# Tokens in three loads, both weight products ahead of the centring, positions ahead of the large pack, values between landmark sums

## The chip, the cores and the metric

The kernel runs on all 8 cores of one Trainium2 chip. Each core computes one of the 8 batches of the output; the statistics of the first normalisation run over all 8 batches, so each core projects all of them itself. There is no communication between cores. The metric is the device time in microseconds (us) of the slowest core: 164.57 us is the median of 3 runs (163.39 to 180.25).

## The reference

```python
def _L0_tok_ref(x, W, b):                       # x: 8 x 375 x 23
    windows = jnp.stack([x[:, i:i + L] for i in range(5)], axis=2)      # L = 371
    h = relu(einsum('blk,ok->blo', windows.reshape(B, L, 115), W) + b)
    return (h - mean(h, axis=(0, 1))) * rsqrt(var(h, axis=(0, 1)) + 1e-5)

h = _L0_tok_ref(x, W, b)                        # 8 x 371 x 128
z = _layernorm(h)
h = h + (z + nystrom_attention(layer_norm(z, ln_g, ln_b), ...))         # two calls, the first one's output x2 is kept
h = h + ffn(_layernorm(h))                      # distances to 128 positions, softmax, value_weight 128 x 128 x 128, out_W

# nystrom_attention, 8 heads of 64, 64 landmarks:
q_l, k_l = landmark means of q, k               # means over 6 neighbouring tokens
attn1, attn2, attn3 = softmax(q k_l), softmax(q_l k_l), softmax(q_l k)
out = attn1 @ pinv(attn2) @ (attn3 @ v) + depthwise_conv(v, 33 taps)    # pinv: 6 iterations, scaled by a maximum over all 8 batches
```

## The kernel before, in words

A core holds all 8 batches with its own batch first. Of the other seven it needs only the statistics and the landmarks (for the maximum that scales the pseudo-inverse). Everything is float32; a batch is 371 tokens in 3 tiles of 126. Each engine's instructions stand in an order written out by hand, and semaphores join the engines. PSUM is 8 banks of 128 x 512.

The front, up to the landmark keys (some 30 us), is what the change touches. The line numbers are those of the kernel before.

- **Loads** (L272 to L278, SyncE, one hardware queue): `win`, the windowed tokens, in five loads (`XLOADS`) of 1, 1, 2, 2 and 2 batches, 185.5 KB a batch; then `wqkt` (512 KB, query and key weights), `pack_b` (identity, centring matrix, landmark selection), `pack_c` (1152 KB: value and output weights, convolution bands), `pack_d` (128 KB: positions, output weight), `rows`. ScalarE loads `pack_a` (token weights). GpSimd waits for `pack_b` and then issues the 1 MB loads of the value weight, `v_hi`, six at once; the last two wait until the tokens and all four weight products have been used (`g_mm` 4), since they overwrite them.
- **Token projection** (L300): TensorE multiplies one batch into one bank; ScalarE evacuates it with ReLU into `ht` (L720), VectorE takes its statistics (L1068). After the eighth batch: aggregate (L1070), root (L729), reciprocal (L1072), then the normalisation of `ht` in place, five batches on VectorE (L1078), three on ScalarE (L734).
- **Weight products** (`head_products`, L306): products of the query and key weights of each head, 16 matmuls each. The key half goes to banks 0 and 1 right after the projection; the query half goes to banks 4 and 5 after the centring. ScalarE keeps them (L725: `head_products_kept(0)` to `(3)`).
- **Centring** (L323): per batch three products with the centring matrix into bank (b + 2) % 8; ScalarE evacuates them to `d` (L747), VectorE squares them with a sum, three a batch (L1103, semaphore `var`). `factor_roots(g)` (L742, ScalarE) waits for four more batches' `var`; `folded(g)` (L1090, L1093, VectorE) makes of it the landmark matrices. After batch 3's squares VectorE makes `yn`, the core's own normalised tokens (L1109 to L1114). Ahead of the first square it waits for `pack_d` and prepares the positions (L1082, L1083).
- **Turns and sums**: `ht` and `yn` turned (L329, L336), the positions' squared lengths summed (L333), ScalarE makes `y` (L759). Then, by TensorE's order: landmark sums of group 0 (L346), values 0 (L359), landmarks 0 turned (L353), values 1, landmark sums 1, values 2, landmarks 1 turned. ScalarE keeps sums (L764) and values (L769), VectorE forms `landmarks` (L1127), `p2row` (L1133) and `h` (L1137).
- **Then**: convolution of head pair 0 (L377; waits for all three values), `landmark_keys` (L391), the core's own scores (L415), landmark scores (L398). ScalarE loads the exponential's table (L780) when all values are kept, evacuates the convolution (L784), negates four chunks (L808) and keeps its share of the landmark keys (L788). Behind come the pseudo-inverse, the attention, and from some 86 us on the feed-forward product (L669 to L671).

The two lines that order the squares and the positions before:

```python
            dve.wait_ge(s["ld_d"], 16)
            dve.tensor_scalar(pos_t2[:], pos_t, -2.0, None, ALU.mult).then_inc(s["pos_sq"], 1)
            dve.tensor_tensor(possq[:], pos_t, pos_t, ALU.mult).then_inc(s["pos_sq"], 1)
```

Of the kernel before, what the change touches and what calls it, by code (L numbers as in the profile page):

```python
# [22 lines left out]
P = 128  # L23
# [35 lines left out]
XLOADS = (slice(0, 1), slice(1, 2), slice(2, 4), slice(4, 6), slice(6, 8))  # L59
# [13 lines left out]
def audio_tower(nc, win_in, pack_a_in, pack_b_in, pack_c_in, pack_d_in, wqkt_in, rows_in, vw, out):  # L73
    with ExitStack() as ctx:
# [137 lines left out]
        ld_x0 ld_x1 ld_x2 ld_x3 ld_x4 ld_a ld_b ld_c ld_d ld_qk ld_rows consts pads ones_set warm_set zero_inv betas eyes_set pos_sq  # L212
# [58 lines left out]
        def _(sp):  # L271
# [3 lines left out]
            sp.dma_start(pack_b[:], pack_b_in).then_inc(s["ld_b"], 16)  # L275
            sp.dma_start(pack_c[:], pack_c_in).then_inc(s["ld_c"], 16)
            sp.dma_start(pack_d[:], pack_d_in).then_inc(s["ld_d"], 16)
# [10 lines left out]
        def _(pe):  # L288
# [24 lines left out]
            head_products(0, PAIRS, 0)  # L313


            pe.wait_ge(s["ld_b"], 16)
            for b in range(B):
                k = (b + 2) % 8
                pe.wait_ge(s["hn_a" if b % 2 and b < 6 else "hn_v"], b // 2 + 1 + (b == 7))
                if b >= 6:  # L320
                    pe.wait_ge(s["g_evac"], b - 5)
# [5 lines left out]
            pe.wait_ge(s["d_evac"], 2)  # L327
            for i in range(TILES):
                t = pe.transpose(bank[3][R, cols(i)], ht[:, 0, tile(i)], ident)  # L329
            t.then_inc(s["plain_mm"], 1)  # L330
            pe.wait_ge(s["pos_sq"], 2)
            pe.wait_ge(s["ones_set"], 1)
            pe.matmul(bank[3][:, TILES * P:], ones[:], possq[:], start=True, stop=True).then_inc(s["p2_mm"], 1)  # L333
            pe.wait_ge(s["yn_done"], 1)
            for i in range(TILES):
                t = pe.transpose(bank[2][:, tile(i)], yn[R, i, :], ident[R, R])  # L336
            t.then_inc(s["yt_mm"], 1)

# [17 lines left out]
            def values(i, k, freed):  # L356

                pe.wait_ge(s["d_evac"], freed)
                pe.matmul(bank[k][R, :], y[:, tile(i)], wv, start=True, stop=True).then_inc(s["v_mm"], 1)  # L359

            head_products(4, 0, PAIRS)
            pe.wait_ge(s["d_evac"], 8)
            landmark_sums(0, 1)
            pe.wait_ge(s["ld_c"], 16)
            pe.wait_ge(s["y_evac"], 1)
            values(0, 6, 5)
            landmarks_turned(0, 1)
            values(1, 7, 6)
            landmark_sums(1, 2)
            values(2, 0, 7)  # L370
# [35 lines left out]
            for p in range(PAIRS):  # L406
                if p == 3:
                    pe.wait_ge(s["conv_evac"], 1)
# [10 lines left out]
            pe.wait_ge(s["h_sum"], 1)  # L419
            pe.wait_ge(s["p2_done"], 1)  # L420
# [1075 lines left out]
```

## Time and profile before

| what | before |
|---|---|
| runs, median (lowest to highest) | 164.57 us (163.39 to 180.25) |
| profiled execution, device time | 164.41 us |
| its span, slowest core (5); fastest core (4) | 162.6 us; 160.7 us |
| PE / DVE / ACT / POOL busy, share of the span | 94% / 77% / 71% / 46% |
| chain that ended last | PE 71%, DVE 12%, issue 6%, ACT 4%, DMA 4% |

The span runs from the first to the last instruction of a core; the device time has 1.8 us more around it (164.41 - 162.6). The profile's page shows core 5, the slowest. The front differs from core to core, by when the loads land and by TensorE's granted clock, while what follows it takes nearly the same time on each; so the front's rows are to be read per core. A row of a timeline gives start, duration, engine, line and operation; in square brackets the engine's idle time just before it and what ended it.

### The profile page before, as it was taken

How to read it: one execution, taken by the hardware profiler on the slowest of the kernel's cores; microseconds unless marked ns; L12 is line 12 of the kernel's file. 1: busy time of each engine (PE TensorE's matmuls, PEld its weight loads, DVE VectorE, ACT ScalarE, POOL GpSimd, SP SyncE). 2: the span in 40 equal slices, each digit the busy share in tenths (PEclk: the TensorE clock that was granted, in tenths of full speed). 3: DMA queues.
4: the chain of work that ended last, by engine and by line, in shares of the span. 5: the costliest groups of instructions: out<-in, count | busy, mean ns of one | idle time of the engine just before them, and what ended most of it. 6: DMA issues, size and time to landing. Idle time of an engine off the chain costs nothing.

```text
span 162.6 us, 3758 instructions; the slowest of 8 cores (160.7 to 162.6 us)
## 1 busy us (share of the span) xinstructions
PE 152.7 (94%) x1283; PEld 116.3 (72%) x1283; DVE 125.6 (77%) x412; ACT 115.9 (71%) x348; POOL 75.0 (46%) x85
## 2 busy tenths in 40 slices
PE   7895999999979989998999999999999999999993
PEld 3354995676657675878798878787876888886872
DVE  0167795688988968665329999998999988999891
ACT  3267775976677788863464899889888778886850
POOL 4005902018002203017001029999699885699780
PEclk9999699999999999999999999999999999999999
DMA  5899999999999999999860000000000000000000
GB/s 122 221 309 287 241 294 314 341 341 347 288 216 216 210 222 210 212 220 202 155 137 0 4 0 2 0 2 4 2 0 0 0 0 16 6 0 0 2 16 15
DMA packets 4312, 21.02 MB, mean 129 GB/s; under 512 B 466, under 2 KB 1605, under 8 KB 2117
## 3 DMA queue, kind: packets, MB, share of 16 engines
q0 software_dynamic: 2304, 16.78, 42.2%
q1 hardware_dynamic: 1845, 3.94, 8.5%
q8 instruction: 10, 0.16, 0.4%
q10 hardware_dynamic: 144, 0.07, 0.3%
q14 instruction: 9, 0.07, 0.1%
HBM read 20.59 MB, written 0.19 MB: 128 GB/s over the span
## 4 chain that ended last, share of the span: by engine, by line
PE 71%; DVE 12%; issue 6%; ACT 4%; DMA 4%; SPq 1%; ACTq 0%; DVEq 0%
PE bank L669 9%; PE bank L671 9%; PE bank L670 9%; DVE acc L1414 8%; PE bank L442 7%; PE bank L391 5%; PE bank L323 4%; DMA win<-win_in 4%; PE bank L300 3%; PE bank L398 2%; PE bank L359 2%; PE bank L446 2%; DVE u_tok L1431 2%; PE bank L377 2%; PE bank L620 2%
## 5 line engine op out<-in xcount | busy, mean ns | idle before, releaser
L1059 POOL TENSOR_TENSOR acc<-acc,zring 126x512 f32<-126x512 f32 x41 | 52.5, 1291 | 15.3 <-ACT zring L966 13.3
L966 ACT ACTIVATE zring<-bank,fa 126x128 f32<-126x128 f32 x164 | 46.2, 395 | 8.9 <-PE bank L671 8.7
L1414 DVE SCALAR_TENSOR_TENSOR acc<-bank,fa,acc 126x128 f32<-126x128 f32 x172 | 46.3, 341 | 2.1 <-PE bank L671 1.9
L669 PE MATMUL bank<-v_hi,xhi 128*126 128x512 f32 x96 | 38.4, 400 | 0.0
L670 PE MATMUL bank<-v_lo,xhi 128*126 128x512 f32 x96 | 37.8, 394 | 0.0
L671 PE MATMUL bank<-v_hi,xlo 128*126 128x512 f32 x96 | 37.8, 394 | 0.0
L669 PEld LDWEIGHTS bank<-v_hi,xhi 128*126 128x126 f32 x96 | 18.0, 187 | 4.4 <-issue 0.4
L671 PEld LDWEIGHTS bank<-v_hi,xlo 128*126 128x126 f32 x96 | 18.0, 187 | 4.3
L670 PEld LDWEIGHTS bank<-v_lo,xhi 128*126 128x126 f32 x96 | 17.9, 186 | 4.0
L1017 POOL DMA_DIRECT2D v_lo<-vw x8 | 7.1, 1001 | 21.6 <-ACT v_lo L808 21.4
L808 ACT ACTIVATE v_lo<-v_hi 128x512 fp32r<-128x512 f32 x22 | 12.6, 628 | 0.0
L1000 POOL DMA_DIRECT2D v_hi<-vw x8 | 4.8, 612 | 16.4 <-DMA pack_b<-pack_b_in 11.6
L1068 DVE BATCH_NORM_STATS2 bnst<-ht 128x6 f32<-128x371 f32 x8 | 4.4, 548 | 8.4 <-ACT ht L720 8.1
L720 ACT ACTIVATE ht<-bank,pack_a 128x371 f32<-128x371 f32 x8 | 4.5, 570 | 6.0 <-PE bank L300 5.8
L1431 DVE TENSOR_REDUCE u_tok<-acc 126x32 f32<-126x512 f32 x8 | 8.5, 1068 | 0.0
L323 PE MATMUL bank<-pack_b,ht 128*126 128x128 f32 x48 | 7.2, 324 | 1.4 <-DVE ht L1078 1.4
L323 PEld LDWEIGHTS bank<-pack_b,ht 128*126 128x126 f32 x48 | 7.0, 238 | 1.5 <-issue 1.5
L1412 DVE TENSOR_SCALAR acc<-bank,fa 126x128 f32<-126x128 f32 x24 | 6.7, 345 | 1.2 <-PE bank L671 1.0
L391 PE MATMUL bank<-landmarks,g_k 128*128 128x256 f32 x32 | 7.5, 388 | 0.0
L966 ACT ACTIVATE acc<-bank,fa 126x128 f32<-126x128 f32 x24 | 6.7, 369 | 1.0 <-PE bank L671 1.0
L391 PEld LDWEIGHTS bank<-landmarks,g_k 128*128 128x128 f32 x32 | 5.8, 190 | 1.9 <-issue 1.0
L1042 POOL TENSOR_TENSOR h<-h,rows 126x384 f32<-126x384 f32 x1 | 1.0, 1003 | 12.2 <-DVE u_tok L1339 12.2
(216 smaller groups left out, 264.6 us busy)
## 6 DMA issues: line engine op xcount, KB each, us to landing
v_hi<-vw POOLq DMA_DIRECT2D x8, 1024.0 KB, 16.9
v_lo<-vw POOLq DMA_DIRECT2D x8, 1024.0 KB, 15.8
pack_c<-pack_c_in SPq DMA_DIRECT2D x1, 1152.0 KB, 12.4
win<-win_in SPq DMA_DIRECT2D x3, 371.0 KB, 7.4
wqkt<-wqkt_in SPq DMA_DIRECT2D x1, 512.0 KB, 9.8
win<-win_in SPq DMA_DIRECT2D x2, 185.5 KB, 3.4
rows<-rows_in SPq DMA_DIRECT2D x1, 192.0 KB, 11.7
pack_b<-pack_b_in SPq DMA_DIRECT2D x1, 190.5 KB, 9.9
```

The lines of the kernel that those rows point to most:

```text
L323: mm = pe.matmul(bank[k][R, cols(i)], ht[:, b, tile(i)], centre, start=True, stop=True)
L391: mm = pe.matmul(bank[4 + p][:, cols(q, 256)], g_k[:, q * PAIRS + p, :], landmarks[:, 4 * n:4 * n + 4, :], start=True, stop=True)
L442: mm = pe.matmul(to[r, cols(p, M)], left[r, p, :], right(r, p), start=True, stop=True)
L669: pe.matmul(to[R, :], xhi[:, i, :], v_hi[:, cols(c, GRP), :], start=True, stop=False)
L670: pe.matmul(to[R, :], xhi[:, i, :], v_lo[:, cols(c, GRP), :], start=False, stop=False)
L671: pe.matmul(to[R, :], xlo[:, i, :], v_hi[:, cols(c, GRP), :], start=False, stop=True)\
L808: act.activation(v_lo[:, cols(c, GRP), :], v_hi[:, cols(c, GRP), :].bitcast(F32), ACT.Copy, scale=-1.0)\
L966: ins = act.activation(to, product_bank(i, c)[R, cols(j)], ACT.Copy, scale=fa[R, i, GRP * c + j:GRP * c + j + 1])
L1017: pool.dma_start(v_lo[:, cols(k, n), :], vw[:, cols(k, n), :], accum_op=ALU.add).then_inc(s[f"ld_v{k}"], 16)
L1059: pool.tensor_tensor(to, to, zring[R, n % ZR, :], ALU.add).then_inc(s["accp"], 1)
L1414: ins = dve.scalar_tensor_tensor(to, prod, w, to, ALU.mult, ALU.add)
L1431: dve.tensor_reduce(o_sum[R, i, cols(k, P // PIECES)], acc[R, i % 2, :, cols(k, P // PIECES)].rearrange("p j c -> p c j"), AX_X, ALU.add)\
```

## The change

- `win` comes in three loads, of 1, 3 and 4 batches; `pack_d` is loaded ahead of `pack_c`.
- The query half of the weight products stands right behind the key half, ahead of the centring (it waits for `relu` 6, as banks 4 and 5 must have been evacuated). The centring uses banks 2, 3, 6, 7, 0, 1, 2, 3.
- VectorE prepares the positions after `folded(0)`, not ahead of the first square, and makes `yn` after batch 2's squares, not batch 3's.
- `factor_roots(0)` stands after the evacuation of batch 6, not 5; `factor_roots(1)` stands ahead of everything that ScalarE keeps.
- TensorE turns `yn` first and `ht` then; values 0 stand ahead of landmark sums 0, values 1 behind them, then the positions' lengths, landmarks 0 turned, landmark sums 1, values 2, landmarks 1 turned.
- ScalarE keeps values 0, sums 0, query products 2, values 1, sums 1, values 2, query products 3.
- The waits for `h_sum` and `p2_done` move from the landmark scores to landmark key 2 (bank 6 in place of bank 3).

```diff
@@ -56,7 +56,8 @@
 SUMS = 4
 ZR = 4
 VLOADS = 8
-XLOADS = (slice(0, 1), slice(1, 2), slice(2, 4), slice(4, 6), slice(6, 8))
+XLOADS = (slice(0, 1), slice(1, 4), slice(4, 8))
+DBANK = (2, 3, 6, 7, 0, 1, 2, 3)
 WARMERS = 3
 WARM = (0, 0, 0, 2, 0, 0)
 CPL = CHUNKS // VLOADS
@@ -209,7 +210,7 @@
             return v.rearrange("p (a m) -> p a m", m=M)
 
         s = {n: ctx.enter_context(nc.semaphore(n)) for n in """
-        ld_x0 ld_x1 ld_x2 ld_x3 ld_x4 ld_a ld_b ld_c ld_d ld_qk ld_rows consts pads ones_set warm_set zero_inv betas eyes_set pos_sq
+        ld_x0 ld_x1 ld_x2 ld_a ld_b ld_c ld_d ld_qk ld_rows consts pads ones_set warm_set zero_inv betas eyes_set pos_sq
...
@@ -273,8 +274,8 @@
                 sp.dma_start(win[:, b, :], win_in[:, b, :]).then_inc(s[f"ld_x{k}"], 16)
             sp.dma_start(wqkt[:], wqkt_in).then_inc(s["ld_qk"], 16)
             sp.dma_start(pack_b[:], pack_b_in).then_inc(s["ld_b"], 16)
+            sp.dma_start(pack_d[:], pack_d_in).then_inc(s["ld_d"], 16)
             sp.dma_start(pack_c[:], pack_c_in).then_inc(s["ld_c"], 16)
-            sp.dma_start(pack_d[:], pack_d_in).then_inc(s["ld_d"], 16)
             sp.dma_start(rows[:], rows_in.partition_broadcast(P)).then_inc(s["ld_rows"], 16)
             for i in range(TILES):
                 sp.wait_ge(s["fin"], i + 1)
@@ -311,30 +312,31 @@
             pe.wait_ge(s["ld_qk"], 16)
             pe.wait_ge(s["relu"], 2)
             head_products(0, PAIRS, 0)
+            pe.wait_ge(s["relu"], 6)
+            head_products(4, 0, PAIRS)
 
 
             pe.wait_ge(s["ld_b"], 16)
             for b in range(B):
-                k = (b + 2) % 8
+                k = DBANK[b]
                 pe.wait_ge(s["hn_a" if b % 2 and b < 6 else "hn_v"], b // 2 + 1 + (b == 7))
+                if b in (4, 5):
+                    pe.wait_ge(s["g_evac"], b - 3)
                 if b >= 6:
-                    pe.wait_ge(s["g_evac"], b - 5)
+                    pe.wait_ge(s["d_evac"], b - 5)
                 for i in range(TILES):
                     mm = pe.matmul(bank[k][R, cols(i)], ht[:, b, tile(i)], centre, start=True, stop=True)
                 mm.then_inc(s["d_mm"], 1)
 
 
-            pe.wait_ge(s["d_evac"], 2)
-            for i in range(TILES):
-                t = pe.transpose(bank[3][R, cols(i)], ht[:, 0, tile(i)], ident)
-            t.then_inc(s["plain_mm"], 1)
-            pe.wait_ge(s["pos_sq"], 2)
-            pe.wait_ge(s["ones_set"], 1)
-            pe.matmul(bank[3][:, TILES * P:], ones[:], possq[:], start=True, stop=True).then_inc(s["p2_mm"], 1)
+            pe.wait_ge(s["d_evac"], 4)
             pe.wait_ge(s["yn_done"], 1)
             for i in range(TILES):
-                t = pe.transpose(bank[2][:, tile(i)], yn[R, i, :], ident[R, R])
+                t = pe.transpose(bank[7][:, tile(i)], yn[R, i, :], ident[R, R])
             t.then_inc(s["yt_mm"], 1)
+            for i in range(TILES):
+                t = pe.transpose(bank[6][R, cols(i)], ht[:, 0, tile(i)], ident)
+            t.then_inc(s["plain_mm"], 1)
 
 
 
@@ -353,21 +355,23 @@
                     t = pe.transpose(bank[k][:, cols(i)], z_tok[:, g * TILES + i, :], ident)
                 t.then_inc(s["zt_mm"], 1)
 
-            def values(i, k, freed):
-
-                pe.wait_ge(s["d_evac"], freed)
+            def values(i, k):
+
                 pe.matmul(bank[k][R, :], y[:, tile(i)], wv, start=True, stop=True).then_inc(s["v_mm"], 1)
 
-            head_products(4, 0, PAIRS)
+            pe.wait_ge(s["ld_c"], 16)
+            pe.wait_ge(s["d_evac"], 6)
+            pe.wait_ge(s["y_evac"], 1)
+            values(0, 0)
             pe.wait_ge(s["d_evac"], 8)
             landmark_sums(0, 1)
-            pe.wait_ge(s["ld_c"], 16)
-            pe.wait_ge(s["y_evac"], 1)
-            values(0, 6, 5)
+            values(1, 7)
+            pe.wait_ge(s["pos_sq"], 2)
+            pe.wait_ge(s["ones_set"], 1)
+            pe.matmul(bank[6][:, TILES * P:], ones[:], possq[:], start=True, stop=True).then_inc(s["p2_mm"], 1)
             landmarks_turned(0, 1)
-            values(1, 7, 6)
             landmark_sums(1, 2)
-            values(2, 0, 7)
+            values(2, 3)
             landmarks_turned(1, 2)
 
             def convolve(p, k):
@@ -404,6 +408,9 @@
             pe.wait_ge(s["lm_done"], 2)
             pe.wait_ge(s["g_evac"], 4)
             for p in range(PAIRS):
+                if p == 2:
+                    pe.wait_ge(s["h_sum"], 1)
+                    pe.wait_ge(s["p2_done"], 1)
                 if p == 3:
                     pe.wait_ge(s["conv_evac"], 1)
                 landmark_keys(0, p)
@@ -416,8 +423,6 @@
                                start=True, stop=True)
             mm.then_inc(s["own_mm"], 1)
             landmark_scores(0, 2)
-            pe.wait_ge(s["h_sum"], 1)
-            pe.wait_ge(s["p2_done"], 1)
             landmark_scores(1, 3)
             for p in range(1, PAIRS):
                 landmark_keys(1, p)
@@ -744,7 +749,7 @@
 
             for b in range(B):
                 act.wait_ge(s["d_mm"], b + 1)
-                act.activation(d[R, cols(b, TILES), :], bank[(b + 2) % 8][R, 0:TILES * P].rearrange("p (i c) -> p i c", c=P),
+                act.activation(d[R, cols(b, TILES), :], bank[DBANK[b]][R, 0:TILES * P].rearrange("p (i c) -> p i c", c=P),
                                ACT.Copy).then_inc(s["d_evac"], 1)
                 if b == 2:
                     act.wait_ge(s["var"], 1)
@@ -752,11 +757,11 @@
                                    scale=(1 + EPS) / P).then_inc(s["own_root"], 1)
                     act.activation(r0[R, :], var128[R, 0:TILES], ACT.Sqrt, bias=eps[R, 0:1], scale=1 / P)\
                         .then_inc(s["own_root"], 1)
-                if b == 5:
+                if b == 6:
                     factor_roots(0)
             act.wait_ge(s["yt_mm"], 1)
             act.wait_ge(s["ld_a"], 16)
-            act.activation(y[:, LEAD:LEAD + T], bank[2][:, LEAD:LEAD + T], ACT.Identity, bias=beta, scale=gamma)\
+            act.activation(y[:, LEAD:LEAD + T], bank[7][:, LEAD:LEAD + T], ACT.Identity, bias=beta, scale=gamma)\
                 .then_inc(s["y_evac"], 1)
 
             def keep_sums(g, k):
@@ -768,14 +773,14 @@
                 act.wait_ge(s["v_mm"], i + 1)
                 act.activation(vb[R, i, :], bank[k][R, :], ACT.Copy).then_inc(s["v_evac"], 1)
 
+            factor_roots(1)
+            keep_values(0, 0)
+            keep_sums(0, 1)
             head_products_kept(2)
-            keep_sums(0, 1)
-            factor_roots(1)
+            keep_values(1, 7)
+            keep_sums(1, 2)
+            keep_values(2, 3)
             head_products_kept(3)
-            keep_values(0, 6)
-            keep_sums(1, 2)
-            keep_values(1, 7)
-            keep_values(2, 0)
 
             act.activation(warm[:], eps[:, 0:1], ACT.Exp)
 
@@ -1078,11 +1083,6 @@
                 dve.tensor_scalar(ht[:, b, LEAD:LEAD + T], ht[:, b, LEAD:LEAD + T], bnmv[:, 0:1], bnr[:, 1:2],
                                   ALU.subtract, ALU.mult).then_inc(s["hn_v"], 1)
 
-            dve.wait_ge(s["ld_d"], 16)
-            dve.tensor_scalar(pos_t2[:], pos_t, -2.0, None, ALU.mult).then_inc(s["pos_sq"], 1)
-            dve.tensor_tensor(possq[:], pos_t, pos_t, ALU.mult).then_inc(s["pos_sq"], 1)
-
-
             def folded(g):
                 n, tiles = slice(g * TWOS, (g + 1) * TWOS), slice(g * TWOS * TILES, (g + 1) * TWOS * TILES)
                 first = TILES if g == 0 else tiles.start
@@ -1103,7 +1103,7 @@
                     ins = dve.scalar_tensor_tensor(squares[R, n, :], d[R, n, :], 1.0, d[R, n, :], ALU.mult, ALU.mult,
                                                    accum_out=var128[R, n:n + 1])
                 ins.then_inc(s["var"], 1)
-                if b == 3:
+                if b == 2:
 
                     dve.wait_ge(s["own_root"], 1)
                     dve.reciprocal(r1[R, 0:TILES], r1_root[R, 0:TILES]).then_inc(s["r1_own"], 1)
@@ -1115,6 +1115,9 @@
                     ins.then_inc(s["yn_done"], 1)
                 if b == 5:
                     folded(0)
+                    dve.wait_ge(s["ld_d"], 16)
+                    dve.tensor_scalar(pos_t2[:], pos_t, -2.0, None, ALU.mult).then_inc(s["pos_sq"], 1)
+                    dve.tensor_tensor(possq[:], pos_t, pos_t, ALU.mult).then_inc(s["pos_sq"], 1)
             folded(1)
             dve.wait_ge(s["betas"], 1)
             dve.wait_ge(s["ld_a"], 16)
@@ -1130,11 +1133,11 @@
                 ins.then_inc(s["lm_done"], 1)
 
             dve.wait_ge(s["p2_mm"], 1)
-            dve.tensor_copy(p2row[:], bank[3][:, TILES * P:]).then_inc(s["p2_done"], 1)
+            dve.tensor_copy(p2row[:], bank[6][:, TILES * P:]).then_inc(s["p2_done"], 1)
             dve.wait_ge(s["plain_mm"], 1)
             dve.wait_ge(s["r0_own"], 1)
             for i in range(TILES):
-                ins = dve.scalar_tensor_tensor(h[R, i, :], d[R, i, :], r0[R, i:i + 1], bank[3][R, cols(i)],
+                ins = dve.scalar_tensor_tensor(h[R, i, :], d[R, i, :], r0[R, i:i + 1], bank[6][R, cols(i)],
                                                ALU.mult, ALU.add)
             ins.then_inc(s["h_sum"], 1)
 
```

## Rows read from the trace of the kernel before

**Rows 1.** Spans and mean clocks of the cores.

```profile
core 1: 161.5 us, clock 1.000
...
core 5: 162.6 us, clock 0.990
```

**Rows 2.** The chain that ended last, core 1, first 46 us: start, us, what.

```profile
2.61 8.92 DMA win<-win_in
...
11.57 1.53 PE bank L300 x4
...
18.20 2.75 DVE big_a L1103 x24
...
21.10 0.65 DVE yn L1114 x3
...
23.75 0.86 PE bank L346 x24
...
27.65 1.07 PE bank L359 x2
...
28.74 0.61 ACT vb L769
...
29.39 0.97 PE bank L377 x12
30.36 4.61 PE bank L391 x20
```

**Rows 3.** TensorE's timeline, core 1, 4 to 37 us.

```profile
5.36 1.41 PE L300 MATMUL bank<-win,pack_a 128*128 128x371 f32 x4
...
13.02 1.16 PE L306 MATMUL bank<-wqkt 64*128 64x128 f32 x16
15.94 5.52 PE L323 MATMUL bank<-pack_b,ht 128*126 128x128 f32 x48 [1.76 <-DVE ht L1078]
```

**Rows 4.** TensorE's weight loads, core 1: when it waited for tokens.

```profile
8.08 0.93 PEld L300 LDWEIGHTS bank<-win,pack_a 128*128 128x128 f32 x4 [1.91 <-DMA win<-win_in]
...
11.57 0.92 PEld L300 LDWEIGHTS bank<-win,pack_a 128*128 128x128 f32 x4 [1.25 <-DMA win<-win_in]
```

**Rows 5.** Stretches of core 1: busy time of the engines, PEclk, DMA share, GB/s.

```profile
8.00:9.00 1.00, 0.92 (x3) 0.67 (x4) 0.00 (x0) 0.00 (x0) 0.00 (x0) 1.00 1.08 279
11.00:12.00 1.00, 0.43 (x2) 0.31 (x3) 0.92 (x2) 0.52 (x1) 0.00 (x0) 1.00 1.08 362
```

**Rows 6.** What VectorE of core 0 waited for: total, times, longest.

```profile
DVE pos_t L1082 <- DMA pack_d<-pack_d_in: 1.7, 1, 1.7
```

**Rows 7.** VectorE's timeline, core 1, 11 to 37 us.

```profile
17.59 0.21 DVE L1082 TENSOR_SCALAR pos_t<-pack_d 128x128 f32<-128x128 f32 x1
...
25.39 0.23 DVE L1090 RECIPROCAL lnt<-lnt 126x12 f32<-126x12 f32 x1 [0.51 <-ACT lnt L742]
```

**Rows 8.** ScalarE's timeline, core 1, 11 to 37 us.

```profile
22.39 0.66 ACT L759 ACTIVATE y<-bank,pack_a 128x371 f32<-128x371 f32 x1 [0.35 <-PE bank L336]
...
24.67 0.49 ACT L764 ACTIVATE big_a<-bank 128x384 f32<-128x384 f32 x1 [0.60 <-PE bank L346]
25.06 0.29 ACT L742 ACTIVATE lnt<-lnt,eps 126x12 f32<-126x12 f32 x1
25.25 0.59 ACT L725 ACTIVATE g_q<-bank 128x512 f32<-128x512 f32 x1
...
29.36 1.28 ACT L780 ACT_TABLE_LOAD   x1
...
33.21 1.07 ACT L788 ACTIVATE big_a<-bank 128x512 f32<-128x512 f32 x2
```

**Rows 9.** The chain that ended last, core 5, first 46 us.

```profile
15.46 7.17 PE bank L323 x48
...
31.13 4.61 PE bank L391 x20
```

**Rows 10.** A stretch of core 5: busy times, PEclk, DMA share, GB/s.

```profile
16.00:17.00 1.00, 1.00 (x7) 1.00 (x6) 0.90 (x3) 1.00 (x3) 1.00 (x2) 0.50 0.66 134
```

## The prediction

> **What bounds the kernel now.** I read the list of cores first. The slowest core, 5, has a span of 162.6 us at a mean clock of 0.990; core 1, at 1.000 throughout, has 161.5 us [rows 1]. The chain of waits says where the two part. Core 5 starts the landmark keys (L391) at 31.13 and ends 131.5 us later; core 1 starts them at 30.36 and ends 131.1 us later [rows 1, 2, 9]. The change touches hardly anything behind the keys, so its worth is the time at which they start, on the core where that is latest.
>
> That start has three parts. The tokens: on core 1 the last load lands 8.92 us after its issue at 2.61, and the centring starts at 15.94 [rows 2, 3]. The centring and squares: on core 1 14.42 us from the first centring product to the keys, on core 5 15.67 (31.13 - 15.46) [rows 2, 3, 9]. Core 5's centring takes 7.17 us, core 1's 5.52 [rows 3, 9], and in that stretch core 5's granted clock is 0.50, which is the 1.2 GHz level [rows 10]; so the fallen clock costs 15.67 - 14.42 = 1.25 us. Third, from landmark sums 0 (23.75) on, TensorE is the chain almost without a gap: sums, values, turns, then the last values kept (0.61) and the convolution (0.97) [rows 2].
>
> I work the change out on core 1, because its centring starts later than core 5's and it has no fallen clock to win back.
>
> **Loads.** Two token products took 1.41 to 1.53 us [rows 2, 3], 0.7 each. Behind the last load there were two, now there are four: +1.4 us, if it lands when it did. It may land earlier. Seven batches of 185.5 KB follow the first, 1299 KB. In the token stretch the queues moved 279 GB/s, later, among larger rows, 362 [rows 5]; that makes 4.7 or 3.6 us, so the gain lies between nothing and 1.1 us. A row of 3 or 4 batches is longer than any token row so far, but the start of the queue stays as it is. I take 0.5, near the middle: the centring starts 0.9 us later (0.3 to 1.4). Two issues fewer on SyncE bring the weights' issue forward, but they queue behind the tokens anyway.
>
> The Trainium skill (DMA: Bandwidth & Descriptors, Queues, rings and completion order) says that each DMA engine consumes one queue's descriptors in ring order. By that rule alone the last token byte keeps its place behind the same bytes, which gives the full +1.4, rival B; the trace agrees that TensorE was released load by load in order [rows 4].
>
> **Weight products.** The second half costs 1.16 us, and TensorE sat idle for 1.76 us between the first half and the centring [rows 3]. It fits with 0.6 to spare, so its cost there is nothing; uncovered, as with late weights, it would be 1.16. It leaves the stretch behind the centring, where it ran beside VectorE's squares. GpSimd's last two value-weight loads are released earlier; they queue behind six others, so nothing is gained. The idle time ahead of the centring shrinks to 0.6 us, so I expect the clock not to fall there: core 5 wins its 1.25 back. If it falls all the same, core 5 ends at 162.6 + 0.9 + 0.35 = 163.85 (the 0.35 is worked out below).
>
> **Positions.** On core 0 VectorE waited 1.7 us for `pack_d` [rows 6], with `d` ready before the end of that; there up to a microsecond is won. On core 1 there was no wait: the positions started at 17.59 and the squares at 18.20, released by ScalarE's `d` [rows 2, 7]. So it is worth nothing on the core that ends last. The positions' 0.4 us now stand ahead of batch 6's squares.
>
> **Squares, `yn`, group 0.** `yn` and its two reciprocals (0.8 us, most of it the 0.65 of [rows 2]) stand one batch earlier, but ahead of `folded(0)` is the same work, so it ends at 23.6 as before. `factor_roots(0)` waits for batch 3's squares, now behind `yn`, at about 21.8. Batch 7's `d` and then `y` follow: `y`, which ran at 22.39 [rows 8], ends near 23.0. Values 0 take 1.07 [rows 2] until 24.1, and landmark sums 0 start 0.35 later than their 23.75 [rows 2].
>
> **The stretch to the keys.** TensorE would now need sums 0 (0.8), values 1 (1.0), the positions' lengths (0.2), turn (0.33), sums 1 (0.79) and values 2 (1.07): until 28.3, 0.4 us before the old 28.72. But ScalarE has `factor_roots(1)` ahead of everything it keeps. The last squares, which the positions push back by 0.4, end at 25.3, and ScalarE stands idle until then; before, the root began at 25.06, behind the kept sums [rows 8]. Root at 25.37, 0.19 later values 0, 0.5 later sums 0, which end at 26.5; before they ended at 24.67 + 0.49 = 25.16 [rows 8]. So landmarks 0 are turned at 26.6; then 0.33 + 0.79 + 1.07 to 28.8, values 2 kept (0.61), convolution (0.97): keys at 30.43, against 30.36 [rows 2]. I take +0.1. Without the stall it would be -0.5; the other bound is another 0.5 us of keeping ahead of the turn, +0.6.
>
> **Table load.** ScalarE keeps the last query products (0.59 [rows 8]) after the last values, 0.5 us more ahead of the exponential's table (1.28), the convolution's copy and four negations. Its two landmark keys, at 33.21 before [rows 8], start at 33.8, and the first ends at 34.3. TensorE's fifth key reuses that bank and is ready at 30.43 + 4 x 0.92 = 34.1 (five keys take 4.61 [rows 2]). That makes +0.25; the bounds are nothing and 0.6. `h_sum` and `p2_done` are due some 1 us before key 2 asks for them.
>
> **Sum.** Core 1: 161.5 + 0.9 + 0.1 + 0.25 = 162.75. Core 5: 162.6 - 1.25 + 0.9 + 0.35 = 162.6. The slowest core stands at 162.8, 0.2 above the 162.6 of before. Around the span are 1.8 us (164.41 - 162.6), so 164.6 us. The profiled execution (164.41) lies 0.2 below the median of the runs (164.57).
>
> **Rivals.** A, the forecast: the cost of four batches behind the last load and ScalarE's order is paid by the clock that no longer falls: 164.6 us, chance 0.46.
>
> B, the loads do nothing: the last one lands when it did, +1.4 in place of +0.9: 165.1 us. For it speaks that the bytes are the same; against it the higher rate among larger rows [rows 5]. Chance 0.20.
>
> C, faster: the last load lands 1.1 earlier (+0.3) and the turn of landmarks 0 does not stall (-0.5): 161.5 + 0.3 - 0.5 + 0.25 = 161.55, so 163.35 us. It wants both rates and VectorE to do better than the rows. Chance 0.18.
>
> D, slower: the clock falls in the token stretch. TensorE used to have two batches (until 6.8) before it waited until 8.08; now it has one, until 6.1, so the idle time grows from 1.3 to 2.0 us [rows 3, 4], longer than the 1.76 ahead of the centring on core 1. Once it decides, the token products behind the second or third load run at 1.2 GHz. Core 5's centring shows the price: 7.17 - 5.52 = 1.65 us [rows 3, 9]. On the last core that makes 162.8 + 1.65 = 164.45, so 166.3 us. [...] Chance 0.12. The Trainium skill (TensorE: Matmul & The Clock Gate, What's actually happening) puts it that "the default state is throttled, and activity releases the throttle"; the trace agrees as far as core 5's clock fell behind its idle time [rows 10].
>
> E, D together with late weights or a second fallen clock: above 167 us, chance 0.04.
>
> **Numbers.** The predicted time is A's, 164.6 us. The range from 163.2 to 166.3 us takes in B, most of C and D's price and leaves out about 2 in 10. 2% of 164.57 is 3.3 us, about what a measurement of this kernel can tell from no change. Only E reaches there on the slow side and nothing that I worked out on the fast side: faster 0.02, same 0.94, slower 0.04.
>
> **What would show it.** Right: the third load lands between 10.0 and 11.5 us, four token products run behind it without a gap, and the centring starts 0.3 to 1.4 us later than before on the same core; both weight products end before it; no core's clock is 0.50 between 14 and 20 us; the squares start as soon as `d` is there on every core; ScalarE waits for the squares ahead of `factor_roots(1)`, and TensorE stalls ahead of L353's first turn; the fifth landmark key waits for ScalarE. Wrong: a centring that starts no later, or a clock of 0.50 between 6 and 13 us, or keys more than 1 us away from 14.4 us behind the centring's start on a core at full clock.

## The result, and the profile after

The changed kernel takes 164.58 us, the median of 21 runs (164.12 to 165.0); the kernel before takes 163.88 us over as many. Runs with cores at a mean clock near 0.83 throughout (some 180 us; three of those 21 of before), and any other run over 1.5% above its kernel's fastest, are left out of every ratio and of the medians given below, and of e9, whose profiled run is such a one, only the four cores at full clock are read. The ratio is 1.0044 with a 95% interval of [1.0029, 1.0059]: slower, by 0.7 us, less than the 2% that count as a change. The time is the one forecast (164.6 us); the direction is not: I forecast 164.6 against 164.57, so no difference, and the 164.57 was the median of only three runs, 163.39, 164.57 and 180.25.

The profile's page of the changed kernel, of its slowest core:

```profile
span 162.8 us, 3760 instructions; the slowest of 8 cores (161.1 to 162.8 us)
...
PE 151.6 (93%) x1283; PEld 114.8 (71%) x1283; DVE 125.4 (77%) x412; ACT 115.5 (71%) x348; POOL 75.0 (46%) x85
...
PEclk9999999999999999999999999999999999999999
```

The span is 162.8 us, the number that the sum gave (on another core than that of the sum), and this core's granted clock stays at 9 tenths or more in every slice. Three rows of the list of cores:

```profile
core 1: 162.3 us, clock 0.997
...
core 5: 162.4 us, clock 0.997
core 6: 162.8 us, clock 1.000
```

The slowest core is 6, at full clock; before it was 5, at 0.990 [rows 1]. No core is at 0.50 ahead of its last microseconds. Core 1, on which the sum was made, went from 161.5 to 162.3 us. Its chain (start, duration, what), to be held against [rows 2]:

```profile
1.67 8.70 DMA win<-win_in
...
10.41 2.78 PE bank L301 x8
...
24.00 1.28 DVE big_a L1103 x12
...
25.31 0.30 ACT lnt L747
25.61 0.48 ACT vb L774
26.09 0.39 ACT big_a L769
...
26.53 0.55 PE bank L355 x3
...
28.96 0.60 ACT vb L774
...
30.06 0.96 ACT L785
...
34.01 0.49 ACT big_a L793
...
34.55 1.13 PE bank L395 x4
```

Before, from landmark sums 0 on, this was TensorE alone but for the last values kept [rows 2]. Now the chain runs over VectorE's last squares (behind the positions), ScalarE's root, values and sums, TensorE for three steps (turn, sums 1, values 2), and then ScalarE again: the last values, the table load, the negations and the first landmark key. The same core's TensorE timeline, for [rows 3]:

```profile
10.41 2.77 PE L301 MATMUL bank<-win,pack_a 128*128 128x371 f32 x8 [1.03 <-DMA win<-win_in]
13.11 2.06 PE L307 MATMUL bank<-wqkt 64*128 64x128 f32 x32
16.14 5.51 PE L328 MATMUL bank<-pack_b,ht 128*126 128x128 f32 x48 [0.98 <-DVE ht L1083]
...
23.21 1.09 PE L360 MATMUL bank<-pack_c,y 128*126 128x512 f32 x2 [0.90 <-ACT y L764]
...
26.53 0.55 PE L355 MATMUL bank<-pack_b,big_a 128*128 128x128 f32 x3 [0.15 <-ACT big_a L769]
...
30.51 3.72 PE L395 MATMUL bank<-landmarks,g_k 128*128 128x256 f32 x16
34.55 1.13 PE L395 MATMUL bank<-landmarks,g_k 128*128 128x256 f32 x4 [0.31 <-ACT big_a L793]
```

Four token products run behind the last load without a gap. Both weight products (2.06) follow at once, and 1.0 us of idle time is left ahead of the centring where there were 1.76. Further down stand the new waits: 0.90 for `y`, a short one ahead of the first turn, and 0.31 in the landmark keys. ScalarE's timeline shows what was late:

```profile
22.42 0.65 ACT L764 ACTIVATE y<-bank,pack_a 128x371 f32<-128x371 f32 x1
25.31 0.30 ACT L747 ACTIVATE lnt<-lnt,eps 126x12 f32<-126x12 f32 x1 [2.24 <-DVE big_a L1103]
...
29.45 0.59 ACT L730 ACTIVATE g_q<-bank 128x512 f32<-128x512 f32 x1
30.06 1.28 ACT L785 ACT_TABLE_LOAD   x1
```

For 2.24 us ScalarE waits for VectorE's squares, with two query products ready to be kept the whole time; one of them (29.45) it keeps later, right ahead of the table load.

To compare the kernels below I take two numbers from the timelines of each profiled run: when the centring starts, as a mean over the 8 cores, and how long a core at full clock takes from there to the first of its own scores (L415 before, L422 after). Behind these scores the rest takes 126.1 to 127.1 us in every kernel here.

| kernel | centring, mean of cores | centring to own scores | ratio to before, 95% interval |
|---|---|---|---|
| before | 15.17 | 19.0 to 19.1 (20.1 on core 0, waiting for `pack_d`; 20.2 at fallen clock) | 1 |
| after | 15.86 | 19.5 to 19.6 | 1.0044 [1.0029, 1.0059] |
| e1: before, three loads | 16.15 (15.78 without core 6) | 18.8 to 19.0 | 1.0019 [0.9982, 1.0055] |
| e2: after, five loads | 15.02 | 19.5 to 19.7 | 0.9977 [0.9945, 1.0009] |
| e3: after, root later | 15.81 | 19.0 to 19.3 | 0.9991 [0.9962, 1.0020] |
| e4: after, queries kept early | 15.79 | 18.9 to 19.1 | 1.0002 [0.9967, 1.0038] |
| e5: after, once more | 15.64 | 19.5 to 19.7 | 1.0059 [1.0016, 1.0102] |
| e6: after, products behind | 15.84 | 19.5 to 19.6 (20.9 at fallen clock) | 1.0133 [1.0064, 1.0203] |
| e7: after, positions last | 16.27 (15.88 without core 7) | 19.0 to 19.3 | 1.0032 [0.9998, 1.0066] |
| e8: five loads, reordered | 15.26 | 18.8 to 19.0 | 0.9944 [0.9916, 0.9973] |
| e9: e8, first root later | 15.0 (four cores) | 18.6 | 0.9935 [0.9902, 0.9968] |
| e10: e8 with three loads | 16.23 (15.87 without core 1) | 18.8 to 18.9 | 0.9992 [0.9965, 1.0018] |
| e11: after, positions first | 15.93 | 19.0 to 19.3 | 1.0054 [1.0021, 1.0088] |

e1 to e4 share their runs of before, and so do e5 to e8 and e9 to e11. Ratios of single steps of 0.3 us often lie within each other's intervals; there the trace decides what moved, and the time only says that it doesn't contradict.

### The profile page after: what moved, and what is told of

It is laid out like the page before. It is cut to its first block, busy times and chain, and to the rows that moved or that the text cites. A ratio compares the mean times of both kernels' runs of the same rounds, so it can differ in the third digit from the quotient of the medians.

```text
span 162.8 us, 3760 instructions; the slowest of 8 cores (161.1 to 162.8 us)
## 1 busy us (share of the span) xinstructions
PE 151.6 (93%) x1283; PEld 114.8 (71%) x1283; DVE 125.4 (77%) x412; ACT 115.5 (71%) x348; POOL 75.0 (46%) x85
## 4 chain that ended last, share of the span: by engine, by line
PE 60%; DVE 16%; ACT 10%; issue 6%; DMA 6%; SPq 1%; ACTq 0%; DVEq 0%
PE bank L674 9%; PE bank L676 9%; PE bank L675 9%; DVE acc L1417 8%; PE bank L447 7%; DMA win<-win_in 6%; DVE big_a L1103 3%; ACT v_lo L813 3%; PE bank L395 2%; PE bank L402 2%; PE bank L451 2%; DVE u_tok L1434 2%; PE bank L301 2%; PE bank L625 2%; PE bank L701 1%
## 5 line engine op out<-in xcount | busy, mean ns | idle before, releaser
L1032 POOL COPY a_own<-big_a 128x512 f32<-128x512 f32 x1 | 0.6, 627 | 14.8 <-ACT big_a L793 14.8
L301 PE MATMUL bank<-win,pack_a 128*128 128x371 f32 x16 | 5.7, 488 | 1.5 <-DMA win<-win_in 1.5
```

Of the source, the lines that this page charges most:

```text
L301: pe.matmul(bank[b][:, 0:T], tok_w, win[:, b, :], start=True, stop=True).then_inc(s["tok_mm"], 1)
```

## The experiments

**e1, the loads alone.** The kernel before, with

```diff
-XLOADS = (slice(0, 1), slice(1, 2), slice(2, 4), slice(4, 6), slice(6, 8))
+XLOADS = (slice(0, 1), slice(1, 4), slice(4, 8))
```

> The kernel before with nothing changed but the tokens in three loads of 1, 3 and 4 batches. Theory (four products behind the last load cost 1.25 us on TensorE, 0.6 of which an earlier landing gives back): the centring starts 0.6 to 0.7 us later than before on the mean of the cores, last landing near 10.2 us, time about +0.6 us (ratio 1.004); the clock still falls to 0.50 around 15 to 19 us on some cores, as the idle time ahead of the centring is untouched. Rival (the loads are neutral and the changed kernel's 0.7 us come from ScalarE's order): ratio 1.000, centring where it was.

The centring starts 0.6 us later (15.78 against 15.17, leaving out core 6). The time's interval holds both theories, so alone it tells nothing. One core tells more. TensorE's timeline and three stretches (busy time of PE, PEld, DVE, ACT, POOL, then PEclk, DMA share, GB/s) of core 6, which ended last:

```profile
11.42 4.45 PE L300 MATMUL bank<-win,pack_a 128*128 128x371 f32 x8 [1.89 <-DMA win<-win_in]
...
18.72 1.45 PE L323 MATMUL bank<-pack_b,ht 128*126 128x128 f32 x11 [1.75 <-DVE ht L1078]
```

```profile
10.00:11.00 1.00, 0.00 (x0) 0.00 (x0) 0.64 (x2) 0.14 (x1) 0.00 (x0) 1.00 0.93 297
11.00:12.00 1.00, 0.58 (x2) 0.35 (x3) 0.00 (x0) 0.00 (x0) 0.00 (x0) 0.85 1.00 358
12.00:13.00 1.00, 1.00 (x3) 0.62 (x2) 0.00 (x0) 0.19 (x1) 0.00 (x0) 0.50 1.15 348
```

TensorE waits 1.89 us for the last load and starts again at 11.42; the granted clock is 1.00 ahead of that, 0.85 on the mean of the next stretch and 0.50 in the one behind, and the four token products take 4.45 us in place of 2.77: 1.7 us, on the chain. This is rival D, in a run where nothing but the loads had changed. Core 2 fell later, at 15.9, ahead of the centring, as cores of the kernel before do.

**e2, the change without its loads.** The same line back to five loads in the changed kernel.

> The changed kernel with the five token loads of before, all else as changed. Theory: the centring starts about 0.6 us earlier than in the changed kernel, time about 164.0 us where the changed one has 164.6 (ratio to before 1.000 to 1.001), no core with a clock of 0.50 ahead of 20 us, so the spread of the runs stays narrow. Rival (loads neutral): as the changed kernel, ratio 1.004.

Centring at 15.02, 0.84 earlier than in the changed kernel, ratio 0.9977: not told apart from the kernel before, but its interval lies below the whole interval of the changed kernel (1.0029 to 1.0059). No core fell. So the 0.7 us that the change costs are the loads'; the rest of it is worth about nothing. That nothing is a sum of two: the way to the own scores is 0.5 to 0.6 us longer than before, and no core's clock falls.

**e3, the second root later.**

```diff
-            factor_roots(1)
             keep_values(0, 0)
             keep_sums(0, 1)
+            factor_roots(1)
```

> The changed kernel with ScalarE keeping values 0 and landmark sums 0 ahead of the second group's root, not behind it. Theory (the root holds up the kept sums, and so TensorE's turn of landmarks 0): the turn starts 0.3 us earlier behind the positions' lengths, landmark keys 0.3 us earlier, time -0.3 us against the changed kernel (ratio to before about 1.0025). Rival (the squares behind the positions set the pace, through the second landmark sums): the turn moves, the second landmark sums do not, ratio 1.004 as the changed kernel.

As the theory has it. TensorE's timeline of core 1:

```profile
25.74 0.49 PE L355 MATMUL bank<-pack_b,big_a 128*128 128x128 f32 x3
26.16 0.86 PE L348 MATMUL bank<-d,fold 126*32 126x128 f32 x24
```

The turn starts without a wait, and sums 1 follow it. From the centring to the own scores 19.2 us, 0.3 less. The time moves the same way (0.9991, with an interval below that of the changed kernel), by more than the 0.3 us that the trace accounts for; the expected 1.0025 lies outside its interval, and why is open.

**e4, the query products kept early.**

```diff
+            head_products_kept(2)
+            head_products_kept(3)
             factor_roots(1)
             keep_values(0, 0)
             keep_sums(0, 1)
-            head_products_kept(2)
             keep_values(1, 7)
             keep_sums(1, 2)
             keep_values(2, 3)
-            head_products_kept(3)
```

> The changed kernel with both halves of the query products kept right behind y, in ScalarE's idle stretch of 2.2 us ahead of the second root. Theory (the last query products, kept behind values 2, delay the table load, the negations and the first landmark key kept, for which TensorE's fifth key waits 0.3 us): that wait is gone, the table load starts 0.5 us earlier relative to the centring, time -0.3 us against the changed kernel (ratio to before about 1.0025). Rival (the fifth key is not on the chain): ratio 1.004.

TensorE's timeline of core 1:

```profile
25.67 0.55 PE L355 MATMUL bank<-pack_b,big_a 128*128 128x128 f32 x3 [0.15 <-ACT big_a L769]
...
29.65 4.68 PE L395 MATMUL bank<-landmarks,g_k 128*128 128x256 f32 x20
```

The 20 instructions of the landmark keys are one block of 4.68 again, and the turn still has its wait. From the centring to the own scores 19.1 us, 0.5 less than the changed kernel. I had expected 0.3: a wait of 0.31 in the middle of the block costs 0.5. The time's interval (0.9967 to 1.0038) reaches into that of the changed kernel and doesn't settle it.

**e5, the changed kernel once more**, beside e6 to e8.

> The changed kernel once more, unaltered, as the yardstick for the runs beside it. Both theories: about 164.6 us; centring at 15.9 on the mean of the cores, 19.5 us from the centring to the core's own scores, no granted clock of 0.50 ahead of 150 us on any core.

1.0059 [1.0016, 1.0102]: slower than before again. No core fell in the profiled run. In one of the timed runs, of 166.63 us, two cores have a mean clock of 0.990.

**e6, the query half behind the centring again.**

```diff
             head_products(0, PAIRS, 0)
-            pe.wait_ge(s["relu"], 6)
-            head_products(4, 0, PAIRS)
...
             t.then_inc(s["plain_mm"], 1)
+            head_products(4, 0, PAIRS)
```

> The changed kernel with the query half of the weight products put back behind the centring (behind the turns). Theory (the product ahead of the centring keeps TensorE busy and so the clock up): the centring starts when it did, TensorE is idle for about 1.7 us ahead of it, and on one to three of the eight cores the granted clock is 0.50 for a stretch beginning between 14.5 and 17 us, which costs that core some 1.2 us; on the other cores 0.1 to 0.3 us more, as the product fills TensorE's wait of 1 us for y. Time +0.2 to +1.2 us against the changed kernel, with a wider spread of the runs. Rival (chance, not the product, kept the clock up in the changed kernel): no fall on any core, spread as narrow, time +0.2 us.

Three cores fell, 0, 1 and 6, from 15.5 to 16.0 on. TensorE's timeline of core 1 and two of its stretches:

```profile
12.82 1.16 PE L307 MATMUL bank<-wqkt 64*128 64x128 f32 x16
15.73 7.17 PE L326 MATMUL bank<-pack_b,ht 128*126 128x128 f32 x48 [1.75 <-DVE ht L1081]
```

```profile
14.00:15.00 1.00, 0.00 (x0) 0.00 (x0) 0.60 (x3) 0.48 (x2) 1.00 (x3) 1.00 0.93 352
16.00:17.00 1.00, 1.00 (x7) 1.00 (x6) 1.00 (x4) 1.00 (x3) 0.93 (x2) 0.50 0.97 98
```

TensorE is idle for 1.75 us, and the centring takes 7.17, as on core 5 before [rows 9, 10]. From there to the own scores it is 20.9 us against 19.5 on the other five cores: 1.4 us. Those five lose nothing, where I had expected 0.1 to 0.3: the product fits into the wait for `y`. Over all profiled runs in which the product stands behind the centring (before, e1, e6: 24 cores) seven cores fell between 14.8 and 16.0 us; over those in which it stands ahead (after, e2 to e5, e7, e8, e10, e11: 72 cores) none did. That is more than chance, so the rival falls. The timed runs say the same: in the 21 of the changed kernel no core of 168 has a mean clock below 0.996, where a core that fell has 0.988 to 0.990. With five loads and the product ahead (e2, e8, e9) none of 200 cores has such a mean, and of the kernel before, in the 53 runs beside e1 to e11, 78 of 424 have. The time moves with it, 1.0133 against e5's 1.0059, though the intervals overlap and the core that ended last in the profiled run, 3, is one at full clock with a late last load.

**e7, the positions behind the last squares.** The three lines of the positions move from `if b == 5:` to ahead of `folded(1)`.

> The changed kernel with VectorE's positions behind the eighth batch's squares, where it waits 0.4 us for the second root, and not between the sixth and seventh. Theory (the positions hold up the last squares, the root behind them, the kept sums and the turn of landmarks 0): root 0.34 us earlier, centring to own scores 0.3 us shorter, 19.2 for 19.5, time -0.3 us. Rival (the turn waits for the positions' lengths on TensorE, which need the positions just as late): root earlier, keys where they were, time 0.

TensorE turns landmarks 0 without a wait and the way to the own scores is 19.2 us, 0.3 less, as in e3: both take away the same wait. Time 1.0032 [0.9998, 1.0066]; it doesn't separate the theories. Core 7 of this run is a second case of rival D: it waited 2.01 us for the last load, and its four token products took 4.46. The line of them in TensorE's timeline of core 7:

```profile
11.72 4.46 PE L301 MATMUL bank<-win,pack_a 128*128 128x371 f32 x8 [2.01 <-DMA win<-win_in]
```

**e8, a version that puts the findings together.** Five loads, the positions as in e7, and on ScalarE

```diff
-            factor_roots(1)
+            head_products_kept(2)
             keep_values(0, 0)
+            head_products_kept(3)
             keep_sums(0, 1)
-            head_products_kept(2)
+            factor_roots(1)
             keep_values(1, 7)
             keep_sums(1, 2)
             keep_values(2, 3)
-            head_products_kept(3)
```

> The changed kernel with the five token loads of before, both query halves kept in ScalarE's idle stretch, values 0 and sums 0 kept ahead of the second root, and the positions behind the last squares. Theory (the separate gains are for different waits, and add up): centring at 15.0 to 15.2 on the mean of the cores, 18.5 to 18.7 us from there to the own scores, time 0.9 to 1.6 us below the changed kernel, some 163.1 us, and below the kernel before (ratio 0.996). Rival (they remove the same wait twice): centring to own scores 19.1, time about 163.7, no better than before.

163.17 us, ratio 0.9944 [0.9916, 0.9973]: faster than both kernels. Centring at 15.26, near its range; 18.9 us to the own scores, where I had expected 18.5 to 18.7 and the rival 19.1: the gains add up only in part. Beside the kernel before, centring (15.26 against 15.17) and way (18.9 against 19.0) are the same within 0.1 us. What is left to account for the 0.9 us in time (0.4 to 1.4 by the interval) is the clock: no core fell in any of its 10 runs. TensorE of core 3:

```profile
15.91 5.51 PE L328 MATMUL bank<-pack_b,ht 128*126 128x128 f32 x48 [0.86 <-DVE ht L1083]
...
23.18 1.09 PE L360 MATMUL bank<-pack_c,y 128*126 128x512 f32 x2 [1.04 <-ACT y L764]
...
26.18 0.49 PE L355 MATMUL bank<-pack_b,big_a 128*128 128x128 f32 x3
...
30.24 4.68 PE L395 MATMUL bank<-landmarks,g_k 128*128 128x256 f32 x20
```

The first turn (26.18) has no wait any more and the landmark keys are one block again; what is left is the 1.04 us that TensorE waits for `y` ahead of 23.18.

**e9, `y` earlier.** In e8, `factor_roots(0)` from `if b == 6` to `if b == 7`.

> The reordered kernel with five loads (e8) with the first group's root one batch later on ScalarE, behind the eighth d, so that y follows at once. Theory (TensorE's values 0, which wait for y, push landmark sums 0 back by 0.3 to 0.4 us): y and values 0 start 0.2 to 0.3 us earlier, centring to landmark sums 0 is 8.0 us where e8 has 8.3, to the own scores 18.65 where e8 has 18.9, time -0.25 us, some 163.0. Rival (folded(0) or z of group 0 sets the pace): centring to own scores 18.9, time as e8, 163.2.

TensorE's timeline of core 3:

```profile
15.24 5.52 PE L328 MATMUL bank<-pack_b,ht 128*126 128x128 f32 x48 [0.86 <-DVE ht L1083]
...
22.17 1.09 PE L360 MATMUL bank<-pack_c,y 128*126 128x512 f32 x2 [0.70 <-ACT y L764]
```

Values 0 start 6.93 us behind the centring's start (22.17 - 15.24) where e8 has 7.27, and the own scores 18.6. 162.94 us, 0.9935 [0.9902, 0.9968]: faster than before again, and not told apart from e8.

**e10, e8 with the three loads.**

> The reordered kernel (e8) with the change's three token loads. Theory (the loads are a cost of their own, whatever the order behind them): centring 0.6 to 0.7 us later on the mean of the cores, 18.9 us from there to the own scores as in e8, time +0.7 us, some 163.9 (ratio to before about 1.000); now and then a run 2 us above the rest, where the clock falls ahead of the last four token products on one core. Rival (with less to wait for behind them the loads are hidden): time as e8, 163.2.

164.05 us, 0.9992 [0.9965, 1.0018], 18.8 to 18.9 us to the own scores as in e8, and the centring 0.6 us later (15.87 against 15.26, leaving out core 1). The rival falls: the loads cost what they cost in the changed kernel. Core 1 is the third case of rival D: a wait of 1.87 us, products of 4.45 and the centring at 18.72. Cores 4 and 6 are another kind of late: their last load landed near 11.6 and their clock held. TensorE's timeline of core 4, one line:

```profile
11.60 2.77 PE L301 MATMUL bank<-win,pack_a 128*128 128x371 f32 x8 [2.14 <-DMA win<-win_in]
```

**e11, the positions ahead of the squares again**, with `pack_d` still loaded ahead of `pack_c`.

> The changed kernel with the positions back ahead of VectorE's first square, the pack of the positions still loaded ahead of the large one. Theory (the positions between the squares cost 0.34 us; ahead of the squares they are covered where the pack has landed, and pack_d now lands near 13 us): no wait for pack_d on any core, centring to own scores 19.2 us for 19.55, time -0.3 us, as with the positions last (e7). Rival (the squares then start late, as on core 0 before): first square more than 2.3 us behind the centring's start on some cores, time as the changed kernel or above.

VectorE's timeline of core 1, the end of the positions and the first square:

```profile
18.60 0.28 DVE L1088 TENSOR_TENSOR possq<-pack_d 128x128 f32<-128x128 f32 x1
19.25 0.29 DVE L1107 SCALAR_TENSOR_TENSOR big_a<-d 126x128 f32<-126x128 f32 x1 [0.38 <-ACT d L752]
```

The positions end before `d` is there. On every core the first square starts 2.0 to 2.3 us behind the centring's start, none waits for `pack_d`, and the way to the own scores is 19.2 us. So, with `pack_d` loaded early, the positions needn't have moved: core 0's wait [rows 6] is gone without it, and their place between the squares costs 0.3 us. The new order of the two loads is not shown to be needed either: in e1 `pack_d` still comes last, and no core waits for it, as the centring starts later. The time (1.0054 [1.0021, 1.0088]) doesn't show these 0.3 us, which fit within its interval; two cores of this run had a late last load.

## Why the prediction was right, and where it was off

**Loads.** Foreseen: 0.9 later (0.3 to 1.4). Measured: 0.7 on the mean of the cores (15.86 against 15.17), 0.9 on core 6, which ended last (16.41 against 15.51), but 0.2 on core 1, the core of the sum, outside the range. The working holds: 1.25 us for two more products (2.78 against 1.53) less a landing 0.6 us earlier on the mean of the cores (10.16 against 10.75); on cores 0 and 7 the last load landed at 9.5 and 9.8, ahead of the 10.0 that I had named. Rival B does not hold: on core 1 the same bytes were there at 10.37 in place of 11.53. The Trainium skill's ring order (DMA: Bandwidth & Descriptors, Queues, rings and completion order) had given that rival; the trace agrees with the order, as the loads still land one behind the other, and shows a faster pace. That the larger rows made it faster is argued and not shown, since the last load is also issued 0.9 us earlier (at 1.67, against 2.61 in [rows 2]).

**Weight products.** Right: free, and 1.0 us of idle time left (I had said 0.6). That this keeps the clock up ahead of the centring is shown by e6; how the placement does it is open.

**Positions.** Right that it is worth nothing on the last core (core 5 waited 0.4 us for `pack_d`, and its way, 20.2 us, is that of core 2 of e1, which fell too and didn't wait) and about a microsecond on core 0 (20.1 to 19.6 there, the table term below included). Right too that the squares behind them are late; e7 and e11 price that at 0.3.

**Squares, group 0, the stretch to the keys.** Right to 0.3 us. The foreseen times leave out the later centring; with the 0.2 us by which core 1's was later taken off, `y` ends at 22.87 (foreseen 23.0), landmark sums 0 start at 24.04 (24.1), the root at 25.11 (25.37), the keys at 30.31 (30.43). The keys' distance from the centring stayed within 0.1 of before on undisturbed cores.

**Table load.** Right as a mechanism, off in size: "That makes +0.25". From the keys to the own scores core 1 takes 5.10 us (35.61 - 30.51 by its timelines) against 4.61 [rows 2]: +0.5. The wait is 0.31, and the products that it breaks in two lose 0.2 besides. e4 takes back both.

**The clock's credit.** This is the step that failed in the comparison with before: "core 5 wins its 1.25 back", booked in full, and so "0.2 above the 162.6 of before". The mechanism is right: core 5 kept its clock and ended at 162.4, where 162.6 was foreseen. The size is wrong for the time of the slowest core, since another core stands close behind the one that fell. Falls were no accident of one profile: in 41 of the 53 timed runs of the kernel before, the core that ended last is one with a mean clock of 0.988 to 0.990. Taking 1.25 us off each such core shortens the longest span of a run by 0.6 us on the mean, by my estimate; e8 against before gives 0.9 (0.4 to 1.4). The rest of the error is in what I compared with: the 162.6, and the 164.57 of three runs, lie above the 163.88 of 21. The terms as measured are then 0.7 for the loads and 0.5 for the way, less 0.6 to 0.9 for the clock: 0.3 to 0.6 us slower by this estimate, near the 0.7 (0.5 to 1.0) of the runs.

**The sum.** That it gave 162.8 is in part luck. Core 1 was foreseen at 162.75 and ended at 162.3, since its loads cost 0.2 and not 0.9. The 162.8 came on core 6, whose span was 161.3 before: 0.9 for its centring, 0.4 for its way and 0.2 behind that.

**Rivals.** C did not come: the landing gained 1.2 on core 1 but 0.6 on the mean, not 1.1, and the turn stalled. D did, though not in the profiled run of the changed kernel: the clock fell within a microsecond of the start of the products behind the last load, on 3 of the 72 cores with three loads (e1, e7, e10), none of the 24 with five (before, e2, e8). Its price, 1.65 foreseen, was 1.7 in e1. Its condition, an idle time that grows to 2.0 us, "longer than the 1.76", is too simple: core 4 of e10 waited 2.14 us at full clock, core 6 of e1 fell after 1.89. In the 21 timed runs of the changed kernel no core fell. Over the 90 timed runs of all kernels with three loads and the product ahead (after, e3 to e5, e7, e10, e11) six have a core with a mean clock of 0.990, and they take 166.0 to 166.6 us, where 166.3 was foreseen; of the 25 with five loads (e2, e8, e9) none has.

## What to carry to other kernels

Merging loads ahead of a chain of products pays in landing time and is charged in products that can no longer start: here 0.6 us won and 1.25 lost, so count the work that stands behind the last piece. Work moved into an engine's idle gap can be worth more than the gap, as it kept TensorE's clock up ahead of the centring on every core of 72. And where the time is that of the slowest of eight cores, a gain on the core that is last is worth only the distance to the next one (here 0.6 to 0.9 of 1.25 us): look at which core is next, and at several runs. In an order written by hand, an instruction that waits (here a root for the last squares) belongs behind everything that is ready.

## What the runs showed of the hardware that I had not expected

A wait of 0.31 us in the middle of 20 back-to-back matmuls cost 0.5 us (4.61 to 5.10), and only 0.31 of it is idle in the timeline. Each of these matmuls lasts 0.38 us in the trace and one starts every 0.23 (4.61 / 20), so neighbours overlap by 0.15 us; that the break gives up this overlap is my estimate of the rest.

An idle time of TensorE alone did not decide the clock: 2.14 us kept it in e10, 1.75 and 1.89 us lost it in e6 and e1. In the kernel before, core 1 kept it through 1.76 us ahead of the centring [rows 3], while core 7 lost it at the centring behind 1.06. TensorE's timeline of core 7 before, and of core 1 of e10, which lost it at its last load:

```profile
14.56 7.17 PE L323 MATMUL bank<-pack_b,ht 128*126 128x128 f32 x48 [1.06 <-DVE ht L1078]
```

```profile
11.36 4.45 PE L301 MATMUL bank<-win,pack_a 128*128 128x371 f32 x8 [1.87 <-DMA win<-win_in]
```

The landing of the last token load varies more from core to core than I took it to. With three loads the products behind it started between 9.3 us (core 4 of e5) and 11.9 us (core 3 of e6), with five between 9.7 and 11.6 (both in e8). A core where that is late ends late without any fall of the clock: the four above 11.3 us that kept it (e6, e10, e11) ended at 162.4 to 163.8. Why the landing varies is open: no run here was made to tell the cores' shared memory from the queue itself.
